# Where the stand-in tokens of an expert's empty slots come from: found once in the first batch, or in every half tile

### What is the reference?

```python
# x: (32, 256, 256); ctx: (32, 256, 192); 16 heads; 8192 tokens in all
x = x + cross_attention(layernorm(x), ctx)
xf = layernorm(x).reshape(8192, 256)
logits = xf @ gate_w + gate_b                       # 64 experts
top_l, top_i = jax.lax.top_k(logits, 3)
gates = softmax(top_l)
oh = one_hot(top_i.reshape(-1), 64)
pos = (cumsum(oh, 0) * oh).sum(-1) - 1              # slot of each (token, expert)
valid = pos < 128                                   # an expert has 128 slots
buf[expert, slot] = xf[token]                       # dropped where the slot is over 127
y = gelu(buf @ w1 + b1) @ w2 + b2                   # 64 experts, 256 -> 1024 -> 256
x = x + sum over a token's experts of gate * valid * y[expert, slot]
```

### What was edited?

The four small matmuls that give the token numbers now run for batch 0 alone. In its iteration VectorE writes them, negated and with the number of the tile taken in, to `taken` (64 experts x 256 tokens); free tokens have the largest values there. The minimum over half tiles is gone from all 32 batches. In iteration 33, the first in which `b1_` is past the last batch (no score maxima there), each of the 16 steps begins with one round on VectorE: `max` takes the eight largest of the 256 values for each expert, and `match_replace` overwrites these eight with -1e9; each waits for the one before. 16 x 8 = 128 free tokens come out. At the end one operation makes `borrowed` from them in place of three. Setting up `tile_base` is left out.

```diff
-        self.valid = not isinstance(self.n, int) or 0 <= self.n < NB
+        fixed = isinstance(self.n, int)
+        self.valid = not fixed or 0 <= self.n < NB
+        self.first, self.ended = fixed and self.n == 0, fixed and self.n == NB
...
-        free = sb("free", [E, TILES * 2])
-        free_low = sb("free_low", [E, TILES])
-        borrowed = sb("borrowed", [E, 2, TILES])
+        taken = sb("taken", [E, NT, P])
+        nearest = sb("nearest", [E, P])
+        borrowed = sb("borrowed", [E, P])
...
-                        for t in range(NT):
+                        for t in range(NT if b4.first else 0):
                             mm(wd_ps[0:E, 1, t * P:(t + 1) * P], hots[:, t, :], far[:], start=True, stop=False)
                             last = mm(wd_ps[0:E, 1, t * P:(t + 1) * P], ones[0:1, 0:E], iota[0:1, :], start=False, stop=True)
                         last.then_inc(before_p, 1)
...
-                            wait(pe, free_s, b4.n + 1)
+                            wait(pe, taken_s, 2)
...
+                def nearest_free(r):
+
+                    wait(dve, nearest_s, 2 * r)
+                    wait(dve, taken_s, 2)
+                    v.max(nearest[:, 8 * r:8 * r + 8], taken[:].rearrange("e t p -> e (t p)")).then_inc(nearest_s, 1)
+                    wait(dve, nearest_s, 2 * r + 1)
+                    v.match_replace(taken[:].rearrange("e t p -> e (t p)"), nearest[:, 8 * r:8 * r + 8],
+                                    taken[:].rearrange("e t p -> e (t p)"), -1.0e9).then_inc(nearest_s, 1)
+
                 for s in range(NH):
+                    if b1_.ended:
+                        nearest_free(s)
                     if b1_.valid:
...
-                        wait(dve, free_s, b4.n)
-                        v.tensor_reduce(free[:, bass.ts(b4.n, 2 * NT)], wd_ps[0:E, 1].rearrange("e (h t) -> e h t", t=P // 2),
-                                        AX.X, ALU.min).then_inc(free_s, 1)
+                        if b4.first:
+                            for t in range(NT):
+                                v.tensor_scalar(taken[:, t, :], wd_ps[0:E, 1, t * P:(t + 1) * P], -1.0, float(-t * P),
+                                                ALU.mult, ALU.add).then_inc(taken_s, 1)
...
-            dve.wait_ge(free_s, NB)
-            half = free[:].rearrange("e (b h) -> e h b", h=2)
-            v.tensor_tensor(borrowed[:, 0, :], half[:, 1, :], tile_base[0:E, :], ALU.add).then_inc(borrowed_s, 1)
-            v.tensor_tensor(free_low[:], half[:, 0, :], half[:, 1, :], ALU.min).then_inc(borrowed_s, 1)
-            dve.wait_ge(borrowed_s, 2)
-            v.tensor_tensor(borrowed[:, 1, :], free_low[:], tile_base[0:E, :], ALU.add).then_inc(borrowed_s, 1)
+            dve.wait_ge(nearest_s, 2 * NH)
+            v.tensor_scalar(borrowed[:], nearest[:], -1.0, float(P), ALU.mult, ALU.add).then_inc(borrowed_s, 1)
```

More of the change, by code:

```diff
@@ L140, in build @@
         far = sb("far", [P, P], BF16)
-        tile_base = sb("tile_base", [P, TILES])
         power = sb("power", [P, NT])
@@ L273, in build @@
         slot_s, tok_s, tile_s = sem("slot_s"), sem("tok_s"), sem("tile_s")
-        free_s, borrowed_s, borrowed_p = sem("free_s"), sem("borrowed_s"), sem("borrowed_p")
+        taken_s, nearest_s, borrowed_s, borrowed_p = sem("taken_s"), sem("nearest_s"), sem("borrowed_s"), sem("borrowed_p")
         ln1_s, xn_s, ln2_s, rx_s, rg_s = sem("ln1_s"), sem("xn_s"), sem("ln2_s"), sem("rx_s"), sem("rg_s")
@@ L291, in build @@
         N_CONST = 6
-        POOL_CONST = 15
+        POOL_CONST = 13
         W_CONST = 12
@@ L658, in _ @@
             pe.wait_ge(neg2_s, NB * 2)
-            pe.wait_ge(borrowed_s, 3)
-            tr(wa_ps[:, 0, 0:E], borrowed[:].rearrange("e h b -> e (h b)"), ident[0:E, 0:E]).then_inc(borrowed_p, 1)
+            pe.wait_ge(borrowed_s, 1)
+            tr(wa_ps[:, 0, 0:E], borrowed[:], ident[0:E, 0:E]).then_inc(borrowed_p, 1)
             def expert_turn(use, r):
@@ L716, in _ @@
             pe.wait_ge(x2T_s, NB)
-            pe.wait_ge(free_s, NB)
             pe.wait_ge(idx_d, 3)
@@ L1189, in _ @@
             g.iota(iota_i[:, 0:1], [[1, 1]], base=0, channel_multiplier=1).then_inc(pool_c, 1)
-            g.iota(iota_i[:, 1:1 + TILES], [[P, TILES]], base=P, channel_multiplier=0).then_inc(pool_c, 1)
-            pool.wait_ge(pool_c, 13)
+            pool.wait_ge(pool_c, 12)
             g.tensor_copy(token[:], iota_i[:, 0:1]).then_inc(pool_c, 1)
-            g.tensor_copy(tile_base[:], iota_i[:, 1:1 + TILES]).then_inc(pool_c, 1)
             ramp_up(iteration, FIRST, 1)
```

### Where does the old version spend its time?

The page is one execution under the profiler, slowest core; times in us unless marked ns, Lnnn a source line. Parts: engine busy times, 40 slices in busy tenths (PEclk is TensorE's granted clock), DMA queues, the critical chain, the costliest instruction groups (busy, mean ns, idle before and its releaser), DMA issues. The chain is left out here.

```text
span 1575.5 us, 34977 instructions
## 1 busy us (share of the span) xinstructions
PE 1360.9 (86%) x10319; PEld 1084.7 (69%) x10319; DVE 770.0 (49%) x2394; ACT 671.8 (43%) x1636; POOL 702.1 (45%) x1171
## 2 busy tenths in 40 slices
PE   3688898899899788888988988869899899999997
PEld 2466666666666566666666666559788799888886
DVE  2456677677678677667766766621111111111111
ACT  3255555555555455545545555513222222222222
POOL 4234545545545544544544453334443444443433
PEclk9999899899889989989988998969999999999999
DMA  5334544544534544543454444649999999999993
GB/s 123 97 92 121 135 110 123 136 110 127 142 105 128 140 107 117 124 131 102 124 132 114 117 115 110 216 146 322 306 286 303 304 301 346 298 328 308 300 314 86
DMA packets 220189, 281.47 MB, mean 179 GB/s; under 512 B 15472, under 2 KB 189168, under 8 KB 220144
## 3 DMA queue, kind: packets, MB, share of 16 engines
q1 hardware_dynamic: 207856, 262.03, 55.7%
q0 software_dynamic: 12288, 18.88, 5.6%
HBM read 227.90 MB, written 52.43 MB: 178 GB/s over the span
## 5 line engine op out<-in xcount | busy, mean ns | idle before, releaser
L873 DVE TENSOR_REDUCE mx<-sm_ps 128x2 f32<-128x512 f32 x512 | 341.8, 684 | 218.5 <-PE sm_ps L464 217.6
L759 ACT ACTIVATE prob<-st_ps 128x512 f32<-128x512 f32 x512 | 293.0, 593 | 180.9 <-PE st_ps L474 178.8
L464 PE MATMUL sm_ps<-k_stack,q_stack 96*128 96x256 bf16 x1024 | 216.6, 297 | 128.3 <-DMA k_stack<-k_dram 126.9
L1232 POOL DMA_INDIRECT out<-prob,idx_out x64 | 102.9, 1608 | 257.5 <-DMA out<-prob,idx_out 168.6
L464 PEld LDWEIGHTS sm_ps<-k_stack,q_stack 96*128 96x128 bf16 x1024 | 87.5, 104 | 184.1 <-issue 126.0
L474 PE MATMUL st_ps<-q_stack,k_stack 98*128 98x256 bf16 x1024 | 211.1, 290 | 0.7 <-ACT prob L759 0.5
L487 PE MATMUL av_ps<-prob,v_ones 128*32 128x256 f32 x2048 | 161.5, 440 | 0.0
L831 ACT ACTIVATE prob<-sm_ps,b1c 128x128 f32<-128x128 f32 x256 | 73.2, 369 | 185.3 <-PE sm_ps L679 185.3
L831 ACT ACTIVATE prob<-st_ps,b1c 128x128 f32<-128x128 f32 x256 | 73.2, 369 | 179.0 <-PE st_ps L679 179.0
L679 PEld LDWEIGHTS sm_ps<-prob,w1r 128*128 128x128 f32 x1024 | 122.1, 196 | 2.5 <-DVE prob L1046 0.9
L679 PE MATMUL sm_ps<-prob,w1r 128*128 128x128 f32 x1024 | 122.4, 279 | 0.5 <-DVE prob L1046 0.5
(11 more groups left out here) (155 smaller groups left out, 2347.1 us busy)
## 6 DMA issues: line engine op xcount, KB each, us to landing
w1r<-in_L_ffn_w SPq DMA_DIRECT2D x64, 1024.0 KB, 7.6
w2r<-in_L_ffn_w SPq DMA_DIRECT2D x64, 1024.0 KB, 5.7
q_dram<-q_parts SPq DMA_DIRECT2D x32, 384.0 KB, 2.7
k_dram<-k_parts SPq DMA_DIRECT2D x32, 384.0 KB, 2.7
q_stack<-q_dram SPq DMA_DIRECT2D x64, 192.0 KB
k_stack<-k_dram SPq DMA_DIRECT2D x64, 192.0 KB
rows_dram<-rows SPq DMA_DIRECT2D x32, 320.0 KB, 2.3
xb<-in_x SPq DMA_DIRECT2D x32, 256.0 KB, 9.3
```

What stands on the lines that cost most here:

```text
L464: last = mm(sm_ps[h % 2][:, t], q_stack[p][0:ROWS, h, t * P:(t + 1) * P], k_stack[p][0:ROWS, h, :], start=True, stop=True)
L759: nc.scalar.activation(prob[quad % 2][:, s % 4], st_ps[s % 2][:], ACT.Exp, scale=float(HD) ** -0.5).then_inc(prob_s, 1)
L873: v.tensor_reduce(mx[b1_.parity][:, :, s], sm_ps[s % 2][:], AX.X, ALU.max).then_inc(mx_s, 1)
L1232: g.indirect_dma_start(out_rows[:, :], bass.IndirectOffsetOnAxis(ap=idx_out[p][:], axis=0), y[p], None, compute_op=ALU.add).then_inc(y_out ...
```

### What were the times without the change?

| what | value |
|---|---|
| median time | 1589.41 us |
| span of the profiled execution | 1575.5 us |
| TensorE busy (matmuls) | 1360.9 us, 86% |
| VectorE busy | 770.0 us, 49% |
| ScalarE busy | 671.8 us, 43% |
| GpSimd busy | 702.1 us, 45% |
| first and last minimum over half tiles (`free`) | 152.5 us, 1036.4 us |
| share of the 16 DMA engines, hardware queue | 55.7% |
| largest wait of TensorE, `sm_ps` L464 for `k_stack` | 126.9 us, 32 times |

### Did it help?

The edit cost 0.6% of the run time.

The change made the kernel slightly slower. Over 20 runs each the median went from 1593.96 us to 1603.74 us; the ratio is 1.006 with a 95% interval of 1.0037 to 1.0083, so about 9.6 us, between 6 and 13 us. The three runs of before that the first part gives had a median of 1589.41 us, 4.6 us under that of the twenty. A ratio in this document compares the runs of two kernels without those more than 1.5% above the fastest of their kernel, while the medians given are of all runs.

A forecast was written before the change was run, and what follows sets the result against it. The prediction took the round trip from k projection to the next scores to bound the loop, unchanged, and VectorE's rounds to lengthen iteration 33: 1589.4 + 6 - 1 = 1594 us, range 1584 to 1602.

The forecast's parts named there:

- the 16 search rounds: Iteration 33, VectorE: 0.95 us per round, 15 us in all, exceeding the window by 7 to 8 us; iteration ends 6 us later.
- the saving of 1.2 us: Last batch's way to the table: four matmuls and the minimum fall away, about 1 us saved.
- TensorE reaches the wait 0.7 us earlier and waits longer; the period stays: Loop, 32 batches: 22 us of TensorE and 13 us of VectorE work vanish for about nothing.
- the round trip: Closes each iteration: k projection, its rest on VectorE, GpSimd split, DRAM store, stack load; next first scores wait 3.85 us.
- The strongest rival, 1604 us: Iteration 33's 15 us almost whole on the chain, longer pauses costing TensorE clock; slower by over 0.5% had chance 0.20.
- the choice of tokens for the empty slots: Experts: which tokens fill the few empty slots should not change the time of gather and scatter.
- The base: Time of the kernel before from which the forecast started: 1589.4 us.
- the forecast 5: Iteration 33 to the table: end 6 us later, less about 1 us saved on the last batch's way.

### Why was the prediction right in iteration 33 and wrong in the loop?

The prediction said 1594 us, within half a per cent of before; it was 1603.74 us, 0.6% slower.

**The main cause of the slowdown, as far as the traces can price it, is the search in iteration 33: 6.4 of the 9.6 us.** The prediction had said that the 16 search rounds do not fit beside VectorE's other work in this one iteration and end it 6 us later, and this part came out. Sixteen dependent rounds of 0.95 us (a maximum of 0.41 us, a load of the eight values of 0.08 us, a replacement of 0.40 us) are 15 us of VectorE work in an iteration of 15.5 us in which it was already busy for more than half of the time. VectorE was busy for 20.6 of 22 us there, and the iteration took 21.9 us in place of 15.5 us. The experts wait for the table of slots that comes at the end of this chain. From the start of this iteration to the table it took 51.3 us against 44.9 us before, and 43.7 us with the search left out. So the rounds cost 7.6 us where 6 were forecast, and the saving of 1.2 us was forecast as 1. The length of this stretch comes back from kernel to kernel: two more that had the search took 51.3 us (with the matmuls put back) and 51.4 us (with the later loads held back), and the kernel before with these loads held back took 44.9 us. With the small matmuls doubled in the kernel before it was 45.7 us and with four times as many 53.7 us, so added TensorE work lengthens it too.

**The failing step is "TensorE reaches the wait 0.7 us earlier and waits longer; the period stays".** The first half of it held: four matmuls fewer per batch shortened nothing. But the end of TensorE's work in an iteration is also what releases the next loads, those of the second eight heads' q and k. In the kernel before they left 3.6 us behind the load that TensorE is about to wait for, in the kernel after 2.8 us, and the awaited scores started 8.6 us after its issue and not 7.9 us. All other legs of the round trip were the same within 0.1 us (first scores to k projection 11.3 us in both, k projection to store 6.6 us, store to load 4.5 us). In the two profiled executions the iteration went from 30.2 to 30.9 us, and the mean wait from 3.7 to 5.2 us. The kernel after without the search showed the same 2.8 and 8.6 us. That the later loads disturb the awaited one is shown by holding them back until it has landed: the scores then came 7.5 us after its issue, and the kernel after took 1540.7 us, 3.1% less than before the change. Not all of these 3.1% is the collision; the greater part is TensorE's clock, as said below.

How much of the 9.6 us the collision is stays open. The stretch with the search explains 6.4 us, which leaves about 3 us (0 to 7 by the interval) for the loop. The profiled executions differ by 18.6 us in the loop, more than the whole slowdown, but two executions with the same matmuls differ by 13 us, so one profile of each can't price it. The total times do not rank the two causes either. Leaving out the search alone gave 1602.8 us, 0.53% slower than before (interval 0.05 to 1.01%), and putting back the matmuls alone gave 1601.4 us, 0.69% slower (0.25 to 1.13%): each by itself left the kernel about as slow as the two together. With the matmuls put back the later loads left 3.6 us behind the awaited one again, but the scores came 8.3 us after its issue, and the iteration (30.7 us) went only part of the way back.

The Trainium skill, "DMA: Bandwidth & Descriptors", section "Two DMAs through the same engine are not ordered", says that within one queue of a DMA engine descriptors start in order but are pipelined, so that a later one can complete while an earlier one has not finished writing. No run here shows such an order of completion. The traces do show transfers of both under way together: between the issue of the awaited load and the scores the DMA engines moved 1.2 MB on average in the kernel before, 1.5 MB in the kernel after and 0.9 MB with the later loads held back.

**The strongest rival, 1604 us, has the measured number, but by luck.** It had the 15 us of rounds almost whole on the chain, and they cost 7.6 us. Its other half, longer pauses that cost TensorE its clock, did not show between before and after: the stretch from the first scores to the k projection, where the clock is low, took 11.3 us in both, at a granted clock of 0.78 and 0.79 on average, with mean waits of 3.7 and 5.2 us. It is real at the other end: where the wait shrank (the loads held back in the kernel after, the matmuls done four times) the same stretch took 9.6 and 9.0 us. The Trainium skill, "TensorE: Matmul & The Clock Gate", section "HAM oscillation — how this bites in real kernels", describes this pattern, a wait for a DMA in every tile after which the next tile begins at the low clock. The trace agrees: in the kernel before the granted clock was 0.50, the lower of the two levels (1.2 GHz), for the first 5 us after a wait of 3.85 us that ended at 672.09 us (columns: busy us of PE, PEld, DVE, ACT, POOL, then the clock):

```profile
672.00:674.00 2.00, 1.91 (x10) 1.59 (x11) 0.89 (x2) 0.60 (x1) 0.00 (x0) 0.50 0.82 238
674.00:676.00 2.00, 2.00 (x16) 0.88 (x18) 0.95 (x3) 1.58 (x3) 0.83 (x1) 0.50 0.81 192
676.00:677.00 1.00, 1.00 (x10) 0.38 (x3) 0.00 (x0) 0.00 (x0) 1.00 (x2) 0.50 0.20 71
677.00:678.00 1.00, 1.00 (x11) 0.89 (x10) 0.41 (x2) 0.23 (x1) 0.67 (x1) 1.00 0.15 59
```

**That the choice of tokens for the empty slots is free** stands as far as the runs go: the experts took 535 to 552 us over eight kernels with either choice, in no order that follows it.

**The base** was low by chance: the three runs of before had a median of 1589.4 us, twenty have 1594.0 us. Of the distance between 1594 and 1603.7 us these 4.6 us are nearly half; 1.4 us is the stretch with the search (6.4 us for the forecast 5), and the remaining 3 us or so are left for the loop, which was put at nothing.

### What carries over to other kernels?

Work taken from an engine in the shadow of a wait can even cost time: look at which transfers the engine's progress releases, and whether the wait is for a transfer that these will meet. Where an awaited load and a later one are in flight together, hold the later one until the first has landed and measure; here this gained 3.1%, about five times what the change had cost, though it made another wait appear (47 us in all for the rows that are loaded last). A one-time search is cheap only where its engine is idle: an iteration in which the largest item drops out need not be empty, and its busy time plus the new work, less its length (9.6 + 15 - 17 = 7.6 us), told the delay within 2 us: the end came 6.4 us later.

### What was not expected of the hardware?

- The loads for the second eight heads, issued 2.8 us behind the awaited one, cost it 1.1 us (8.6 us against 7.5 us with these loads held back), and issued 3.6 us behind it 0.3 us (7.9 us against 7.6 us).
- Holding them back gave 3.1%, over half of it not from the load itself but from TensorE's clock: in the kernel after, the stretch from the first scores to the k projection took 9.6 us in place of 11.3 us, the load 1.1 us less. In the kernel before it was 9.8 us in place of 11.3 us, and the load only 0.3 us less.
- With the matmuls done four times TensorE's granted clock fell to its lower level in the middle of an iteration, while it was busy; its last idle time, 1.61 us, had ended at 662.59 us. Rows of that kernel (busy us of PE, PEld, DVE, ACT, POOL, then the clock):

```profile
669.00:671.00 2.00, 2.00 (x15) 1.55 (x14) 0.87 (x2) 0.60 (x1) 1.65 (x5) 1.00 0.78 185
671.00:673.00 2.00, 2.00 (x8) 1.44 (x7) 1.00 (x13) 0.00 (x0) 1.78 (x4) 0.52 0.94 169
673.00:675.00 2.00, 2.00 (x13) 1.20 (x16) 1.17 (x2) 1.24 (x3) 1.62 (x5) 0.50 0.23 84
```

No run here shows why it fell there.
